# The chunks of x of a kernel's second part fetched by GpSimd in indirect transfers, in place of one transfer on the sync queue

## What was changed

The row numbers of a chunk are held on chip: `rows` (partition p, tile t: 128 t + p) is loaded with the weights, and GpSimd turns it into unsigned integers and adds 512 for the following chunk. At the head of its step GpSimd waits for the buffer, makes the row numbers (one conversion, three small additions, two of which only write a scratch tile) and starts four indirect transfers, one for each tile of 128 rows of 512 bytes. The sync queue no longer fetches `xb`; VectorE waits for 64 increments in place of 16.

```diff
-                if nxt.exists():
-
-                    wait(sp, ln1, (nxt + -2).count(3, 3))
-                    sp.dma_start(xb[nxt.parity][:, :, :], x1_chunks[nxt.number()]).then_inc(xb_loaded[nxt.parity], 16)
...
         @block.gpsimd
         def _(pool):
+            pool.wait_ge(weights.loaded, 16 * 14)
+            pool.tensor_copy(row_f[:, :], weights.rows_sb[:, :]).then_inc(rows_loaded, 1)
+            pool.wait_ge(rows_loaded, 1)
             pool.memset(half_neg[:, :], -0.5)
+            pool.memset(row_step[:, :], float(TOK))
...
+            def gather_chunk(nxt):
+                wait(pool, ln1, (nxt + -2).count(3, 3))
+                wait(pool, xb_loaded[1 - nxt.parity], (nxt + -1).count_of_parity(64, 64))
+                pool.tensor_tensor(row_wait[:, :], eps_ct[:, :], row_step[:, :], ALU.add)
+                pool.tensor_copy(row_u[:, :], row_f[:, :]).then_inc(rows_made, 1)
+                pool.wait_ge(rows_made, nxt.count(2, 1))
+                pool.tensor_tensor(row_f[:, :], row_f[:, :], row_step[:, :], ALU.add).then_inc(rows_made, 1)
+                pool.wait_ge(rows_made, nxt.count(2, 2))
+                pool.tensor_tensor(row_wait[:, :], eps_ct[:, :], row_step[:, :], ALU.add)
+                for t in range(CT):
+                    pool.indirect_dma_start(xb[nxt.parity][:, t, :], None, x1_rows,
+                                            bass.IndirectOffsetOnAxis(ap=row_u[:, t:t + 1], axis=0)).then_inc(xb_loaded[nxt.parity], 16)
+
             def step(i):
                 nxt, m, t = i + 1, i + -1, i + -2
+                if nxt.exists():
+                    gather_chunk(nxt)
                 if m.exists():
...
-                        dve.wait_ge(xb_loaded[nxt.parity], nxt.count_of_parity(16, 16))
+                        dve.wait_ge(xb_loaded[nxt.parity], nxt.count_of_parity(64, 64))
```

More of the change, by code:

```diff
@@ L27 @@
 BF16 = mybir.dt.bfloat16
+U32 = mybir.dt.uint32
 ROWS, COLS, D = 32, 256, 128
@@ L651, in __init__ @@
         self.tri_sb = sb("tri_sb", [128, EXPERTS, EXPERTS])
+        self.rows_sb = sb("rows_sb", [128, CT])
         self.loaded = ctx.enter_context(nc.semaphore("second_loaded"))
@@ L658, in load @@
                          (self.vm_sb[:, :], n["value_mask"]), (self.bo2_sb[:, :], n["b_out2"]), (self.wo2_sb[:, :], n["w_out2"]),
-                         (self.router_sb[:, :], n["router"]), (self.tri_sb[:, :, :], n["tri"]), (self.w1_sb[:, :, :], n["w1"]),
+                         (self.router_sb[:, :], n["router"]), (self.tri_sb[:, :, :], n["tri"]), (self.rows_sb[:, :], n["rows"]), (self.w1_sb[:, :, :], n["w1"]),
                          (self.w2_sb[:, :, :, :], n["w2"])):
@@ L663, in wait_loaded @@
     def wait_loaded(self, engine):
-        engine.wait_ge(self.loaded, 16 * 13)
+        engine.wait_ge(self.loaded, 16 * 14)
 def second_part(nc, x1, out, weights):
@@ L698, in second_part @@
         z1 = sb("z1", [128, CT, D])
+        row_f = sb("row_f", [128, CT])
+        row_step = sb("row_step", [128, CT])
+        row_wait = sb("row_wait", [128, CT])
+        row_u = sb("row_u", [128, CT], U32)
         hnT = sb("hnT", [D, TOK])
@@ L741, in second_part @@
         ln1 = sem("ln1")
+        rows_made = sem("rows_made")
+        rows_loaded = sem("rows_loaded")
         ln1_root = sem("ln1_root")
@@ L808, in steps @@
                 run(Row(0, i, CHUNKS))
+        x1_rows = x1.rearrange("c s d -> (c s) d")
         x1_chunks = x1.rearrange("c s d -> (c s) d").rearrange("(i t p) d -> i p t d", p=128, t=CT)
@@ L1259, in host_layouts @@
         "tri": np.tile(one_if(np.arange(EXPERTS)[None, :] < np.arange(EXPERTS)[:, None]), (128, 1, 1)),
+        "rows": (np.arange(CT)[None, :] * 128 + part[:, None]).astype(np.float32),
         "masks": np.concatenate([hidden] * 2, axis=1),
```

## The program it belongs to

```python
x = L0_attn_x                                    # 32 x 256 x 128
x = x + layernorm(attn(layernorm(x)))            # first part: 16 heads of 64, rotary, over 256 tokens
# second part, on y = layernorm(x):
hn = layernorm(y, ln1_w, ln1_b)
q, k, v = split(hn @ in_proj_w.T + in_proj_b)    # 16 heads of 8, causal, over 32 tokens
x1 = y + softmax(q k / sqrt(8)) v @ out_proj_w.T + out_proj_b
hn2 = layernorm(x1, ln2_w, ln2_b)
gates = top_2_of_8(softmax(hn2 @ router_w.T))
x = x + layernorm(x1 + sum_e gates[e] * gelu(hn2 @ w1[e]) @ w2[e])
```

## Where the time went without the edit

| | before |
|---|---|
| median of 3 runs | 1904.48 us (1904.14 to 1905.34) |
| the profiled execution: time, span | 1904.5 us, 1902.7 us |
| PE (TensorE matmul) busy | 1761.4 us, 93% |
| PEld (weight load) busy | 1461.3 us, 77% |
| DVE (VectorE) busy | 1423.8 us, 75% |
| ACT (ScalarE) busy | 1071.3 us, 56% |
| POOL (GpSimd) busy | 943.0 us, 50% |
| DMA, all engines, over the span | 52 GB/s |

### Profiler output for the unedited kernel

How to read it: one execution, slowest core, us unless ns; L and a number is a source line. 1 busy time by engine, 2 the same in 40 slices (tenths; PEclk the granted TensorE clock), 3 DMA queues, 4 the chain that set the end, 5 groups by cost and what they waited for, 6 DMA issues and landing times. The chain is left out here.

```text
span 1902.7 us, 50901 instructions
## 1 busy us (share of the span) xinstructions
PE 1761.4 (93%) x17106; PEld 1461.3 (77%) x17106; DVE 1423.8 (75%) x3758; ACT 1071.3 (56%) x3089; POOL 943.0 (50%) x1255
## 2 busy tenths in 40 slices
PE   5999999999999999999999996499999999999997
PEld 3777777777777777777777774388888888888886
DVE  4777677677777777777777774579888788888885
ACT  2666666666666666566666664346554554545552
POOL 1656666666666666666666663134433333334322
PEclk8999999999999999999999999699999999999999
DMA  4223222222222223223223221000000010000000
GB/s 163 75 68 76 73 65 74 70 66 76 68 68 76 66 69 77 65 68 77 66 67 77 67 68 33 23 2 19 18 18 19 24 30 19 18 19 18 18 13 23
DMA packets 104380, 99.78 MB, mean 52 GB/s; under 512 B 20673, under 2 KB 70722, under 8 KB 103874
## 3 DMA queue, kind: packets, MB, share of 16 engines
q1 hardware_dynamic: 103392, 96.79, 19.8%
q10 hardware_dynamic: 866, 1.26, 0.2%
HBM read 22.47 MB, written 8.39 MB: 16 GB/s over the span
## 5 line engine op out<-in xcount | busy, mean ns | idle before, releaser
L428 DVE SCALAR_TENSOR_TENSOR turned_ab<-qk_p,bqk_sb,turn_sb 128x512 f32<-128x512 f32 x512 | 360.3, 745 | 283.3 <-PE qk_p L534 283.1
L286 POOL TENSOR_TENSOR qk<-turned_ab,swapped_b 128x512 f32<-128x512 f32 x256 | 325.9, 1273 | 409.5 <-DMA swapped_b<-turned_ab 324.8
L340 ACT ACTIVATE probs_T<-turned_p 128x768 f32<-128x768 f32 x256 | 208.1, 813 | 406.8 <-PE turned_p L589 406.8
L348 ACT ACTIVATE probs<-scores,neg_max 128x256 f32<-128x256 f32 (+1 forms) x1024 | 415.6, 426 | 6.6 <-DVE neg_max L437 6.6
L437 DVE TENSOR_REDUCE neg_max<-scores 128x2 f32<-128x512 f32 (+1 forms) x512 | 257.4, 544 | 5.2 <-PE scores L578 0.5
L1131 PEld LDWEIGHTS down<-w_sb,mid 128*128 128x128 f32 x2048 | 247.2, 192 | 11.8 <-ACT mid L895 1.6
L589 PE MATMUL turned_p<-ident,probs 128*128 128x128 f32 x1536 | 217.0, 277 | 41.9 <-DVE heads_T L451 32.8
L1131 PE MATMUL down<-w_sb,mid 128*128 128x128 f32 x2048 | 249.3, 275 | 1.2 <-DVE acc L977 1.2
L895 ACT ACTIVATE mid<-up 128x512 f32<-128x512 f32 x256 | 149.7, 607 | 167.4 <-PE up L1122 162.2
L534 PE MATMUL qk_p<-x_hl,w_hl 128*128 128x256 f32 x1536 | 236.2, 289 | 5.1 <-DVE turned_ab L428 5.1
L296 POOL TENSOR_SCALAR probs<-probs,inv 128x256 f32<-128x256 f32 x512 | 240.7, 484 | 0.0
(11 more groups left out here) (118 smaller groups left out, 2730.3 us busy)
## 6 DMA issues: line engine op xcount, KB each, us to landing
swapped_b<-turned_ab SPq DMA_DIRECT2D x1024, 64.0 KB, 2.0
x_in<-in_x SPq DMA_DIRECT2D x32, 128.0 KB, 2.2
x_res<-in_x SPq DMA_DIRECT2D x32, 128.0 KB, 2.4
x<-x_new SPq DMA_DIRECT2D x32, 128.0 KB, 1.9
xb<-x SPq DMA_DIRECT2D x16, 256.0 KB, 3.2
xr<-x SPq DMA_DIRECT2D x16, 256.0 KB, 3.1
out<-fin SPq DMA_DIRECT2D x64, 64.0 KB, 1.8
w_sb<-in_w SPq DMA_DIRECT2D x2, 1024.0 KB, 8.0
```

The source lines that it names most:

```text
L286: pool.tensor_tensor(qk[row.parity][:, side, 2 * j:2 * j + 2, :], turned_ab[n % 4][:, 0, :, :], swapped_b[n % 4][:, :, :], ALU.add).then_i ...
L340: act.activation(probs_T[u % 2][:, :], turned_p[:, 0:2 * KEYS], ACT.Copy).then_inc(probsT_copied, 1)
L348: last = act.activation(probs[u % 4][:, h, at:at + keys], scores[u % 2][:, h, at:at + keys], ACT.Exp, bias=neg_max[u % 4][:, t, h:h + 1], ...
L428: last = dve.scalar_tensor_tensor(out=turned_ab[n % 4][:, :, c, :], in0=part, scalar=bqk_sb[:, col:col + 1], in1=turn_sb[:, side, :, :], o ...
```

## Timing with the edit

Change in run time: +0.25%.

| | before | changed |
|---|---|---|
| median of 15 runs | 1905.37 us | 1910.23 us (1908.18 to 1914.09) |
| ratio to before, 95% interval | 1 | 1.0025 (1.0016 to 1.0033) |
| span of the profiled execution | 1902.7 us | 1907.6 us |
| GpSimd busy | 943.0 us | 1019.1 us |
| TensorE busy | 1761.4 us | 1756.2 us |

One of the 15 runs of the kernel before took 5869.87 us, and the ratio leaves it out; the other 14 lie between 1901.79 and 1909.26 us.

The account below looks back on a forecast made before the run. The prediction took TensorE to set the pace in steady steps, with GpSimd's gap before the low half deciding the cost. It summed 1904.5 + 6.5 (first chunk's fetch) + 5 (steady steps) = 1916 us, range 1908 to 1942.

Parts of the forecast that it names:

- The first chunk's fetch at the seam: Start of second part, nothing hides the fetch: 1.1 us preparation, 5.8 us issue, 2.6 us landing; 6.5 us in the sum.
- The steady steps: GpSimd's gap between root and low half: 6.9 us of work in 6.55 us, 0.35 us late in 14 steps, 5 us.
- case of 1.0 us an issue: GpSimd's gap in each steady step holds all the new work; only 4.5 us at the second part's start remain, 1909 us.
- Nothing gained from the sync queue: In steady steps nothing on TensorE's chain waits for the sync queue's fetch, so taking the transfer off it gains nothing.

## Afterwards

### Why the prediction was right in its mechanism and wrong in its size

**The main cause.** The changed kernel is 4.8 us slower because the first chunk of the second part is fetched with nothing to hide it. From GpSimd's first instruction of that part to VectorE's first statistics 8.55 us pass in place of 2.70. With the first chunk alone given back to the sync queue, the kernel took 0.9996 times the time before; with only the first chunk fetched by GpSimd it took 1.0026 times, the whole loss. With one plain transfer by GpSimd in place of the first chunk's four, the stretch from VectorE's first instruction to the statistics fell from 8.53 to 5.25 us, so the three further issues are the largest part of it.

**The first chunk's fetch at the seam, forecast at 6.5 us: right, in part by luck.** It measured 5.85 us in the profile, within the 3.0 to 6.3 us of the timed runs. The parts were off against each other. I reckoned 1.1 us from the start to the first issue, where 2.0 us passed: the row numbers are first copied, and GpSimd then waits for VectorE's constants. I reckoned 5.8 us for the four issues and 2.6 us to land behind them, where the issues took 5.0 us and the landing, counted from the end of the last one, 1.5 us. A transfer's 2.5 us to landing count from the start of its issue, so part of the landing is the issue itself.

**The steady steps, forecast at 5 us: wrong, and this is the step that failed.** The prediction said that the new work does not fit into GpSimd's idle stretch between the root and the low half, so that the low half comes late and TensorE waits for it. It priced an issue at 1.45 us, an estimate above GpSimd's rows of 1.01 and 1.27 us for other instructions, reckoned 6.9 us of work in a gap of 6.55 us, and so 0.35 us of loss in each of 14 steps. An issue measured 0.95 us with 0.30 us to the next, 1.25 us together; the new work took 5.79 us, the low half was ready 0.26 us before the matmul that needs it, and from the first low half to the last the kernel took 619.0 us, where it took 620.2 us before. The term was nothing.

The mechanism behind the term was right. When 0.90, 1.25 and 2.50 us of further GpSimd work were put into each step, TensorE waited 0.22, 0.61 and 1.84 us in a step, which leaves 0.64 to 0.68 us free each time; so the gap is some 6.45 us, close to the 6.55 us reckoned. In the kernel before it is that short in eleven of the fifteen steps, and not in 14; in the other four GpSimd has about 1.8 us more. At a difference of 0.2 us in the price, times four issues, the term goes from several us to nothing: it was a term with an edge, and a middle value was a poor way to put it in the sum. The same prediction's case of 1.0 us an issue, in which only the seam is left, gave 1909 us, close to the 1910 us measured; with the measured 1.25 us its own sums would have given an estimated 1910 to 1911 us (6.1 us of work in a gap of 6.55, and about 6 us at the seam).

**Nothing gained from the sync queue: right.** VectorE did not wait for the chunks from the second on before and does not now; with those fifteen fetched by GpSimd and the first by the sync queue, the time is level with the kernel before.

**What an issue is.** Each issue occupies GpSimd for 0.95 us, and the next instruction of its list starts only behind it; the data land 2.5 us after the start of the issue. The Trainium skill, page "DMA: Bandwidth & Descriptors" (the prediction called it "DMA Engines"), section "SWDGE vs HWDGE vs iDMA", says that for a transfer issued from GpSimd software on that engine computes the descriptors. The trace agrees as far as it shows it: the 0.95 us are GpSimd's. The Trainium skill's page "Perfetto Trace Analysis", section "DMA Instruction — SWDGE (GPSIMD)", says that the profiler's end of such an instruction is the end of descriptor generation and not of the data. The trace agrees here too, with 0.95 us for the instruction and 2.5 us to the landing.

### What to carry to other kernels

Before moving a transfer to an engine that computes, look for two places: the gap in that engine's steady list, and the first use, where no earlier work hides the fetch. When the new work and the gap differ by less than the uncertainty of one instruction's price, the forecast is two cases, with a chance for each, and not their middle. Fetches of the first chunk deserve the shortest path there is, even where all later ones can take another.

### What the runs showed of the hardware that was not expected

- The price of an indirect transfer of 128 rows of 512 bytes is very even: 0.94 to 0.96 us of GpSimd in the steps, 1.04 to 1.09 us for the first of a chunk and 1.20 to 1.21 us for the first of the kernel, with 0.30 us to the next. One plain transfer of 256 KB took GpSimd 1.00 us, so four times the data cost GpSimd about what one indirect tile does.
- A stall of TensorE is not paid by its length alone. Behind waits of 0.59 to 0.69 us the granted clock stayed at 1.00 and the next group of 128 matmuls at 3.70 us. Of nine waits of 1.8 to 1.9 us, eight were followed by a stretch at 0.59 to 0.75, in which the same group took up to 5.78 us; behind one of them, of 1.83 us, the clock stayed at 1.00. So with 2.50 us of further work on GpSimd the steady steps lost 37.6 us, of which 16.7 us were matmuls that took longer; with 1.25 us they lost 9.6.
- The idle stretch of an engine is not the same in every step. GpSimd's gap before the low half was 6.3 to 6.8 us in eleven steps of the kernel before and 8.1 to 8.3 us in four, in which TensorE paused by itself for some 1.7 us; a gap read in one step holds for that step only.
